# Graph network kernel: the hat weights of a pair of groups are computed ahead of the copies of the pair's records

### Which function is being tuned?

```python
def _basis(edge_attr):
    v = edge_attr * (KS - 1)
    lo = jnp.floor(v)
    f = v - lo
    ...
    idx = jnp.clip(lo[:, None, :] + bits[None], 0, KS - 1)
    w = jnp.where(bits[None] == 1, f[:, None, :], 1.0 - f[:, None, :])
    basis = jnp.prod(w, axis=-1)
...
x = _layernorm(x + _L0_gnn_ref(x, edge_weight, src, dst, 3), axis=-1)
x = _layernorm(x + _L1_gnn_ref(x, edge_index, edge_attr_3, ...), axis=-1)
x = _layernorm(x + _L2_gnn_ref(x, edge_weight, edge_index), axis=-1)
x = _layernorm(x + _L3_gnn_ref(x, edge_index), axis=-1)
```

### What was edited?

In the loop over pairs, from the second pair on, ScalarE runs `hats` first and the two record copies after it. A wait for the hat weights of the pair before, which ScalarE itself has made, is added ahead. Nothing is added to or taken from the work of any engine.

```diff
                 hats(0, True)
                 for first, end, dense in ((1, DENSE_PAIRS, True), (DENSE_PAIRS, GROUPS // 2, False)):
                     with act.Fori(first, end) as i:
+                        act.wait_ge(s["hats_ready"], i)
+                        hats(i, dense)
                         for slot in range(2):
                             record(i, slot, 2 * i + slot)
-                        hats(i, dense)
```

### What did one profiled run look like?

How to read it: one execution, slowest core, us unless ns; L and a number is a source line. 1 busy time by engine, 2 the same in 40 slices (tenths; PEclk the granted TensorE clock), 3 DMA queues, 4 the chain that set the end, 5 groups by cost and what they waited for, 6 DMA issues and landing times. The chain is left out here.

```text
span 11101.0 us, 276399 instructions
## 1 busy us (share of the span) xinstructions
PE 6776.1 (61%) x98084; PEld 5874.5 (53%) x98084; DVE 6525.0 (59%) x12918; ACT 2911.9 (26%) x6601; POOL 6455.4 (58%) x6504
## 2 busy tenths in 40 slices
PE   3444444442000008887888886788887788887777
PEld 1222222221000008887877776678786688876677
DVE  5554444445552596666566664566664566664766
ACT  0111111112221355554222221122221122221444
POOL 3556666666887105554566666466666466665444
PEclk7666555555555559998899998799998799998888
DMA  3000000004553587666233331233331233331565
GB/s 79 8 8 9 9 9 9 9 9 138 190 196 116 210 291 245 229 231 208 86 95 92 92 96 47 75 98 100 100 98 48 75 100 101 100 99 43 196 208 201
DMA packets 597195, 1208.74 MB, mean 109 GB/s; under 512 B 233524, under 2 KB 439653, under 8 KB 588646
## 3 DMA queue, kind: packets, MB, share of 16 engines
q1 hardware_dynamic: 413626, 1136.15, 30.6%
q0 software_dynamic: 174080, 63.69, 3.8%
q10 hardware_dynamic: 9216, 5.77, 0.2%
HBM read 971.73 MB, written 233.40 MB: 109 GB/s over the span
## 5 line engine op out<-in xcount | busy, mean ns | idle before, releaser
L1743 POOL DMA_INDIRECT arena<-node_table,index_slots x3312 | 3129.9, 945 | 1884.2 <-issue 1002.8
L606 POOL DMA_INDIRECT records_by_block<-arena x1616 | 1547.3, 957 | 1013.4 <-issue 910.0
L1225 POOL TENSOR_TENSOR arena<-arena 128x416 f32<-128x416 f32 x980 | 926.4, 945 | 1418.6 <-ACT arena L1321 1418.1
L1284 PE MATMUL ps<-x_parts,arena 128*128 128x32 bf16 x36015 | 1054.4, 177 | 668.6 <-DVE x_parts L1371 637.9
L1284 PEld LDWEIGHTS ps<-x_parts,arena 128*128 128x128 fp8e4 x36015 | 989.5, 96 | 693.0 <-issue 688.9
L1802 PE MATMUL ps<-x_parts,nodes 128*128 128x96 bf16 x18522 | 980.5, 220 | 595.1 <-issue 344.1
L1802 PEld LDWEIGHTS ps<-x_parts,nodes 128*128 128x128 fp8e4 x18522 | 944.8, 106 | 642.0 <-issue 634.8
L1810 PE MATMUL ps<-arena 128*128 128x256 f32 x5292 | 1257.3, 390 | 0.0
L1821 PE MATMUL ps<-arena 128*128 128x160 f32 x6624 | 1023.8, 309 | 122.9 <-DVE arena L2014 121.2
L1810 PEld LDWEIGHTS ps<-arena 128*128 128x128 f32 x5292 | 1000.0, 195 | 122.4
L2030 DVE TENSOR_TENSOR arena<-arena,ps 32x12 f32 x1656 | 256.5, 155 | 1361.4 <-DVE arena L2030 1152.8
(11 more groups left out here) (289 smaller groups left out, 10953.9 us busy)
## 6 DMA issues: line engine op xcount, KB each, us to landing
nodes<-dense_onehots SPq DMA_DIRECT2D x378, 784.0 KB
arena<-onehot_of_dst SPq DMA_DIRECT2D x245, 800.0 KB, 6.3
arena<-onehot_of_src SPq DMA_DIRECT2D x245, 800.0 KB, 4.4
dense_onehots<-nodes SPq DMA_DIRECT2D x63, 1568.0 KB, 6.2
arena<-dst_lane_rows SPq DMA_DIRECT2D x49, 1600.0 KB, 8.9
arena<-node_table,index_slots POOLq DMA_INDIRECT x3312
onehot_of_dst<-arena SPq DMA_DIRECT2D x49, 800.0 KB, 10.5
onehot_of_src<-arena SPq DMA_DIRECT2D x49, 800.0 KB, 4.0
```

Of the source, the lines that this page charges most:

```text
L606: nc.gpsimd.indirect_dma_start(mem.records, bass.IndirectOffsetOnAxis(q.place[:, slot, j:j + 1], 0), q.slot[:, slot, j, :], None).then_inc ...
L1225: nc.gpsimd.tensor_tensor(rest[:, ring, 0:n, :], msg[:, ring, 0:n, :], parts[:, ring, 0:n, 0:C], ALU.subtract).then_inc(s["rest_made"], 1)
L1284: last = nc.tensor.matmul(mem.ps[:, ring, n * C:(n + 1) * C], to_edge[:, slot, t, :], value, start=(part == 0), stop=(part == 2))
L1743: nc.gpsimd.indirect_dma_start(stage[:, slot, j, :], None, table, bass.IndirectOffsetOnAxis(mem.index[:, slot, j:j + 1], 0)).then_inc(s[f" ...
```

### How fast was the old version?

| what | value |
| --- | --- |
| time, median of 3 (lowest to highest) | 11109.95 us (11100.29 to 11111.99) |
| profiled execution: time, span | 11102.69 us, 11101.0 us |
| PE busy, share of the span | 6776.1 us, 61% |
| DVE busy | 6525.0 us, 59% |
| ACT busy | 2911.9 us, 26% |
| POOL busy | 6455.4 us, 58% |
| scatter of the sort (L606, POOL) | 1616 transfers, 957 ns each, starts from 130.9 to 2587.9 us |
| PE's granted clock, mean | 0.782 |

### What happened to the run time?

Run time went down by 3.4%.

| | before | after |
| --- | --- | --- |
| time, median of 4 (lowest to highest) | 11110.97 us (11100.29 to 11115.33) | 10729.88 us (10724.24 to 10735.47) |
| ratio, with its 95% interval | 1 | 0.9658 (0.9642 to 0.9675) |
| span of the profiled execution | 11101.0 us | 10722.4 us |
| first to last start of the sort's scatters | 130.9 to 2587.9 us | 132.8 to 2213.5 us |

The kernel became 381 us faster. In the profiled executions the sort, from its first to its last scatter, went from 2457.0 to 2080.7 us, 376 us less; what comes behind took 8513 us before and 8509 us after.

The account below looks back on a forecast made before the run. It took a ring of waits through three engines to bound the sort (about 2457 us); without it, 242 us in plain and 147 us in dense pairs, together 389 less a little, give 10728 us, range 10690 to 10785.

Parts of the forecast that it names:

- The ring of waits through GpSimd, ScalarE and VectorE: Sort, no engine full: scatter landing, record copy, hat weights, products, next group's places; idle 13.36, 6.82 and 3.82 us.
- The copies behind the weights reach the scatter in time: Sort: record copies move behind the hat weights, but the scatter takes each only a group later.
- The strongest way to the other side: Sort: copies behind 3.3 us of hats reach each pair's scatter later, adding 333 us: 11443 us; slower given 0.02.
- Plain pairs fall to GpSimd's pace: Sort: 16 transfers 1.26 us apart set the pace; 3.5 us of extra idle vanishes, 242 us over 69 pairs.
- An allowance of 7 us for the turn of GpSimd's loop: Sort: "a little" taken off the 389 us gain for GpSimd's loop turn, said to be hidden by idle time.
- Dense pairs fall to VectorE's own chain: Sort: 25.9 us pairs fall to VectorE's 21.0 us plus issue; some 4.6 us less, 147 us over 32 pairs.
- The sum: Whole kernel: plain 242 us and dense 147 us, together 389 us, less a little, giving 10728 us.
- Nothing moves elsewhere: Outside the changed order in the sort: work and order stay as they were.

### Why was the prediction right?

The main cause of the 381 us: before the change VectorE stood 627 us in the sort (100 waits of 6.3 us) for hat weights that ScalarE began only when the record copy of the pair's second slot was done, and that copy waited for the scatter of the pair before to land. During that wait VectorE could not give GpSimd the places of the pair's second group. With the weights ahead of the copies this wait is zero, and the sort takes 2081 us in place of 2457. That this wait is the cause was shown from two sides. Moving VectorE's products behind the second place, with ScalarE's order as it was, gave the same ratio of 0.9658. And 3.3 us more of hat weights in a pair cost the kernel before 323 us, the kernel after nothing that can be told from zero. The gain is less than the 627 us because in plain pairs, where VectorE waited 6.8 us, only 3.2 us a pair were gained before GpSimd's transfers set the pace; in dense pairs, whose pace VectorE's own work now sets, the whole wait of 4.9 us was gained.

- **The ring of waits through GpSimd, ScalarE and VectorE: right.** The prediction read it from three idle times of a plain pair: ScalarE waits 13.36 us for a landing, VectorE 6.82 us for the hat weights, and GpSimd idles 3.82 us ahead of the group that VectorE then places. The largest of them was no measure of the gain: ScalarE still waits 9.90 us for a landing after the change. What counted in plain pairs was GpSimd's.
- **The copies behind the weights reach the scatter in time: right.** The strongest way to the other side was that the record copies, now behind 3.3 us of hat weights, would be that much later for the scatter in every pair. After the change GpSimd starts a group 0.30 us after the transfer before, 8.9 us after the group's copy is done, and with the weights' distance steps done three times over the copy still had 3.11 us to wait for its DMA.
- **Plain pairs fall to GpSimd's pace: right in kind, oversized by 18 us.** 3.5 us a pair were forecast, 242 us; it was 23.71 less 20.47 us, 224 us over 69 pairs. With seven scatters in place of eight in each group, a plain pair fell by 2.5 us more, so the transfers do set the pace. Some 14 of the missing 18 us are a pause of GpSimd of 1.39 us that comes once in 7 pairs; the kernel before has it as well, but there it takes the place of idle time. The other 4 us go with transfers of 0.962 us in place of 0.958 (medians, 16 in each pair).
- **An allowance of 7 us for the turn of GpSimd's loop: wrong.** The forecast took "a little" off for it, on the ground that idle time hid this turn. The loop turns ahead of the first group of a pair, and the idle time there is the ordinary 0.30 us, in the kernel before (at 1618.39 us) as after the change (0.31 us at 1436.53 us). The time that idle time did hide is that of the pause, which was not foreseen.
- **Dense pairs fall to VectorE's own chain: right in kind, undersized by 10 us.** VectorE's work from one product to the first cast of the next pair was read as 21.0 us, "a little more" with the issue between, 4.6 us saved; a pair takes 21.02 us, 4.90 us less than 25.92, 157 us over 32 pairs. The allowance for issue was not needed. One scatter fewer in each group left dense pairs at 20.98 us.
- **The sum, 382 us against 381 measured, is closer than its terms, and that is luck.** The plain pairs were forecast 18 us too high and the dense ones 10 us too low, and the 7 us taken off for a turn of the loop that costs nothing made up nearly all of the difference.
- **Nothing moves elsewhere: right.** What follows the sort took 8513 us before and 8509 us after.

That GpSimd's instructions and not the landing of their data set the pace of plain pairs agrees with the view of the scatter's line in the kernel after (durations in ns, then us to landing):

```profile
L606 POOL DMA_INDIRECT records_by_block<-arena x1616: 955/962/1139, 132.8 to 2213.5; - x180
...
DMA to landing us min/median/max: 2.1/2.1/3.8
```

One instruction lasts 0.96 us and its data land 2.1 us after its issue, yet the next starts 1.26 us after it: transfers overlap in flight, instructions on GpSimd do not. The Trainium skill, Perfetto Trace Analysis, section "DMA Instruction — SWDGE (GPSIMD)", says that the profiled interval of such an instruction ends when its descriptors are generated, not when the data have moved; by that rule the interval must be shorter than the landing, and the trace agrees (0.96 and 2.1 us).

### What carries over to other kernels?

Where three engines each idle and none is full, follow one wait from engine to engine until it closes; a job that stands in such a ring only by its place in an in-order engine's program can be moved out, on the engine that does it or, as well, on the engine that asks for it. The gain here was about the idle time of the engine that sets the pace afterwards, and that has to be found for each kind of iteration: GpSimd in plain pairs (3.5 us of idle beyond the ordinary spacing, 3.2 us gained), VectorE in dense ones (a wait of 4.9 us, 4.9 us gained). A wait that remains is no loss in itself: in the run with the products moved VectorE still stood 228 us for the hat weights, and the time was that of the change.

### What did the runs show that was not expected?

GpSimd pauses within a group, ahead of its second transfer, once in 112 of these indirect transfers. In the kernel after, between transfers that otherwise start 1.26 to 1.27 us apart (plain pairs):

```profile
1009.54 0.96 POOL L606 DMA_INDIRECT records_by_block<-arena  x1 [1.69 <-issue]
...
1152.75 0.96 POOL L606 DMA_INDIRECT records_by_block<-arena  x1 [1.69 <-issue]
```

143.2 us lie between the two: 7 plain pairs of 16 transfers. With 14 transfers in a pair it came after 143.2 us as well, which are 8 of those shorter pairs, again 112 transfers. In the kernel before it lies 166 us apart, again 7 pairs, and there the wait that follows is shorter by as much:

```profile
1028.03 0.96 POOL L606 DMA_INDIRECT records_by_block<-arena  x1 [1.68 <-issue]
1039.01 0.97 POOL L606 DMA_INDIRECT records_by_block<-arena  x1 [2.45 <-issue]
1062.74 0.96 POOL L606 DMA_INDIRECT records_by_block<-arena  x1 [3.83 <-issue]
```

2.45 in place of 3.83 us: the pause was free as long as GpSimd had idle time to hide it, and costs 1.39 us once it sets the pace. So it goes with the number of transfers and not with time; what GpSimd does in it the traces do not show. In dense pairs it is longer, an idle time of 2.21 us (at 429.04 us in the kernel after) in place of 1.69; why stays open too.
